# Order of the first loads, and the place of one GpSimd split, in a fused attention and mixture-of-experts block

### What does this kernel compute?

```python
mod = (_silu(c) @ wmod).reshape(2, 6, 1, -1)          # c: 2 x 128, wmod: 128 x 768
sa, ca, ga, sb, cb, gb = (mod[:, k] for k in range(6))
ga = (2 * (ga >= 0) - 1) * maximum(abs(ga), 0.25)     # gb likewise
h = layernorm(x) * (1 + ca) + sa                      # x: 2 x 1024 x 128, f32
x = x + ga * attention(h)   # a local, a top-10% sparse, a memory and a prediction head, then @ warboss_w + b
h = layernorm(x) * (1 + cb) + sb
# 8 shared experts (w1_s, w3_s: 8 x 128 x 64; w2_s: 8 x 64 x 128) and the best 2 of 8 routed experts
gs = silu(einsum('bsd,ndf->nbsf', h, w1_s)); us = einsum('bsd,ndf->nbsf', h, w3_s)
shared = einsum('nbsf,nfd->bsd', gs * us, w2_s) / 8
x = x + gb * (0.5 * shared + 0.5 * routed)
```

### What does the change do?

The sync engine issues its eight small transfers ahead of the two of x instead of behind them. GpSimd waits for `weights` ahead of the split of the shared weights.

```diff
@@ sync
             for b in range(B):
                 sp.dma_start(cT[:, b:b + 1], column(io["L0_c"][b])).then_inc(q["l_c"], 16)
+            for dst, src in small[0::3]:
+                sp.dma_start(dst, src).then_inc(q["l_small"], 16)
             for b in range(B):
                 sp.dma_start(x_sb[:, NT * b:NT * b + NT, :], x_v[:, NT * b:NT * b + NT, :]).then_inc(q["l_x"], 16)
-            for dst, src in small[0::3]:
-                sp.dma_start(dst, src).then_inc(q["l_small"], 16)
@@ gpsimd
             pool.tensor_tensor(gb, g_abs, g_sign, ALU.mult).then_inc(q["gb_done"], 1)
 
+            pool.wait_ge(q["weights"], 1)
             pool.wait_ge(q["l_ws"], 48)
             pool.tensor_copy(w13sb[:, 0, :, :], w13s).then_inc(q["s_hi"], 1)
             pool.wait_ge(q["s_hi"], 1)
```

### What did one profiled run look like?

The page is one execution under the profiler, slowest core; times in us unless marked ns, Lnnn a source line. Parts: engine busy times, 40 slices in busy tenths (PEclk is TensorE's granted clock), DMA queues, the critical chain, the costliest instruction groups (busy, mean ns, idle before and its releaser), DMA issues.

```text
span 513.5 us, 7872 instructions
## 1 busy us (share of the span) xinstructions
PE 394.1 (77%) x2266; PEld 254.9 (50%) x2270; DVE 310.9 (61%) x883; ACT 273.4 (53%) x492; POOL 114.9 (22%) x156
## 2 busy tenths in 40 slices
PE   0859899679687419768688989994976869999980
PEld 0637445344343307645446555553854555666660
DVE  3454487787877684758666766775466742343223
ACT  2125367756656734853457888874575214555530
POOL 5420101000000000000344554323000034666430
PEclk9999999898989855969987999999695988999995
DMA  9960000000000000010000111100001041122104
GB/s 180 331 187 0 2 0 1 0 0 0 0 0 1 0 0 2 0 43 1 22 26 25 33 37 36 28 17 21 1 0 41 1 102 32 43 61 63 32 26 128
DMA packets 21857, 19.55 MB, mean 38 GB/s; under 512 B 6124, under 2 KB 17124, under 8 KB 21828
## 3 DMA queue, kind: packets, MB, share of 16 engines
q1 hardware_dynamic: 17472, 12.41, 8.6%
q0 software_dynamic: 3216, 6.21, 5.0%
q10 hardware_dynamic: 1140, 0.57, 0.5%
HBM read 14.06 MB, written 5.11 MB: 37 GB/s over the span
## 4 chain that ended last, share of the span: by engine, by line
PE 35%; DVE 24%; issue 15%; ACT 11%; DVEq 2%; DMA 1%; ACTq 0%; POOL 0%; SPq 0%; POOLq 0%
PE pb L1145 27%; ACT early L484 5%; PE pb L1239 4%; DVE early L801 3%; PE pb L1416 2%; DVE early L789 2%; DVE el L1073 2%; DVE early L840 2%; DVE k L796 2%; DVE s_all L848 1%; DVE kmove L779 1%; ACT el L515 1%; DVE el L1043 1%; ACT silu L593 1%; DVE kneg L781 1%
## 5 line engine op out<-in xcount | busy, mean ns | idle before, releaser
L1145 PE MATMUL pb<-w,et 128*128 x184 | 93.2, 631 | 1.2 <-ACT et L585 1.2
L381 POOL DMA_INDIRECT et<-rows_scratch,rows_from x46 | 45.9, 998 | 203.7 <-DVE rows_to L1028 154.3
L484 ACT ACTIVATE early<-s_all,kneg 128x1024 bf16<-128x1024 f32 (+1 forms) x64 | 73.7, 1151 | 16.9 <-DVE kneg L781 16.6
L1145 PE MATMUL pb<-qk,qs 128*128 128x512 f32 x128 | 66.3, 647 | 17.9 <-ACT el L461 16.7
L1073 DVE TENSOR_TENSOR el<-silu,pb 128x512 f32<-128x512 f32 x46 | 31.4, 682 | 70.0 <-ACT silu L593 70.0
L1145 PEld LDWEIGHTS pb<-w,el 128*128 128x128 f32 x368 | 47.3, 195 | 41.5 <-issue 41.5
L1145 PE MATMUL pb<-w,el 128*128 x368 | 51.8, 285 | 13.8 <-ACT el L598 8.3
L388 POOL DMA_INDIRECT y_scratch<-et,rows_to x46 | 45.2, 982 | 54.2 <-DVE et L1081 48.1
L1239 PE MATMUL pb<-ident,el 128*128 128x128 f32 x256 | 39.9, 307 | 10.6 <-DVE el L905 10.3
L1145 PEld LDWEIGHTS pb<-w,et 128*128 128x128 f32 x184 | 32.8, 199 | 28.2 <-issue 26.9
L593 ACT ACTIVATE silu<-pb 128x512 f32<-128x512 f32 x46 | 27.4, 596 | 34.9 <-PE pb L1145 34.5
(11 more groups left out here) (233 smaller groups left out, 644.9 us busy)
## 6 DMA issues: line engine op xcount, KB each, us to landing
w<-in_L_ffn_w_e_dram SPq DMA_DIRECT2D x2, 2048.0 KB, 11.3
x_sb<-y_scratch SPq DMA_DIRECT2D x16, 128.0 KB, 2.5
x_sb<-in_L_attn_x_dram SPq DMA_DIRECT2D x2, 512.0 KB, 6.2
rows_scratch<-x_sb SPq DMA_DIRECT2D x4, 256.0 KB, 2.7
out_dram<-x SPq DMA_DIRECT2D x8, 128.0 KB, 1.9
et<-rows_scratch,rows_from POOLq DMA_INDIRECT x46, 2.9
y_scratch<-et,rows_to POOLq DMA_INDIRECT x46, 2.3
silu<-in_L_ffn_w_s_dram SPq DMA_DIRECT2D x2, 256.0 KB, 4.9
```

The lines of the kernel that those rows point to most:

```text
L381: pool.indirect_dma_start(out=rows_in[:, n % 4, :], out_offset=None, in_=rows_d[b], in_offset=bass.IndirectOffsetOnAxis(ap=rows_from[:, b, ...
L484: act.activation(ajunk, s_all[:, t, :], ACT.Sign, bias=col(kneg, t * 4 + r), accum_out=col(kcount, t) if r == 3 else ksum[:]).then_inc(q[" ...
L1145: return pe.matmul(out, lhsT, rhs, start=start, stop=stop)
```

### What were the times without the change?

| | before |
|---|---|
| time, median of 3 runs | 511.46 us (510.93 to 515.92) |
| the profiled execution: its time, its span | 515.24 us, 513.5 us |
| busy share of PE, DVE, ACT, POOL | 77%, 61%, 53%, 22% |
| issue of x on the sync engine | from 1.72 us, for 1.05 us |
| its eight small transfers | issued from 2.82 us to 8.53 us |
| last fold product read by DVE | 23.94 us |
| first normalised tile begins | 29.94 us |
| 31 to 58 us, the loop over the tiles | PE busy 25.38 us, DVE 9.91 us |

### What was predicted before the run?

A serial path in the first 30 us was taken to reach the end nearly whole, the loop behind it keeping TensorE busy; +1.4 - 1.9 + 2 = +1.5 us, forecast 512.5 us, no change within 1%, range 508.8 to 516.

### What happened to the run time?

| | before | after |
|---|---|---|
| time, median | 513.15 us (510.75 to 515.94) | 515.84 us (513.3 to 521.53) |
| the profiled execution: its time, its span | 515.24 us, 513.5 us | 517.47 us, 515.7 us |

A forecast was written before the change was run, and what follows sets the result against it.

The forecast's parts named there:

- its sum of +1.5 us: Serial path of the first 30 us: +1.4 - 1.9 + 2 = +1.5 us, with an uncertainty of about 3 us.
- Small weights sooner, little of it collected: TensorE's first transpose: small transfers land at 10 to 11 us instead of 13.56, a gain mostly not collected.
- x later, the fold later: Start of the fold: x lands at 12 to 13.5 us, fold starts at 19 to 20.6; 0.6 to 2.2 us lost.
- The scaling undisturbed: VectorE's scaling of the folded weights: two multiplications take 0.49 us instead of 2.39, so 1.9 us come back.
- The split now beside the normalisation: First normalisation on VectorE: GpSimd's split, some 3.2 us long, may hold it up; 1 to 3 us lost, 2 taken.

### Why was the prediction right: the late x costs under 2 us, and the split costs about as much at its new place as at its old one?

- **The outcome.** 512.5 us was forecast, within 1% and with a range of 508.8 to 516; measured were 515.84 us and a ratio of 1.0043, or 2.2 us more. The small change and its terms were right; the sign was only leaned to, since the forecast gave its sum of +1.5 us an uncertainty of about 3. That the median lies inside the range, 0.16 us under its upper end, is luck: the three runs that the forecast started from had their median 1.7 us under that of twenty, and the forecast figure stood only 1.0 us over that start, where its own sum said 1.5. The ratio, taken side by side, is the firmer measure.
- **Small weights sooner, little of it collected: right.** It was said that they would land at 10 to 11 us instead of 13.56; TensorE began at 9.87 us. The Trainium skill, page "DMA: Bandwidth & Descriptors", section "Queues, rings and completion order", says that each DMA engine takes the descriptors of a ring in their order. By that rule the small ones gain from standing ahead of x. The trace agrees in direction, with 13.56 us behind x and 9.87 ahead of it, but 2.47 of these 3.69 us come from the issue alone (the last small transfer is issued at 5.48 us instead of 7.95); from its issue to TensorE's first transpose it takes 4.39 us instead of 5.61, and no run separates the order in the ring from the rest of the traffic.
- **x later, the fold later: right.** x was to land at 12 to 13.5 us and the fold to start at 19 to 20.6; they did at 12.97 and 20.16 us, against 9.64 and 18.41 before. The forecast took 1.4 us for this term, the trace shows 1.75. With GpSimd's split moved behind the last normalised tile and the small transfers first, the fold began at 19.54 us; with the biases and the copies of the transposed weights then also put ahead of the statistics of x, it began at 14.50 us and the kernel ran at 0.9886 of the time before, so it is the program order on VectorE and ScalarE that ties the fold to x, not the fold's own work.
- **The scaling undisturbed: right, slightly under-sized.** 1.9 us were forecast from 2.39 us against 0.49; the stretch from the last product to the first normalising operation shrank from 6.00 to 3.86 us, by 2.14. Most of the difference is a one-row multiplication that ran beside the cast (0.45 us, now 0.28). With the split moved behind the last normalised tile and nothing else changed from the kernel before, the kernel took 0.9960 of the time before, about 2.1 us less.
- **The split now beside the normalisation: right in size, not whole in its cause.** It was said that the normalising operations would be held up like the multiplications, for 1 to 3 us, and 2 was taken. The second and third normalising operations took 1.13 and 2.74 us instead of 0.33, TensorE waited 2.11 us for the second tile, and the stretch to the first projected rows grew from 7.56 to 9.85 us, by 2.29. The forecast counted the split alone, 3.2 us long; the third operation ended at 33.57 us, 0.54 us behind the subtraction and 0.07 behind the zero fill that GpSimd runs next. So about 0.5 of the 2.29 us is a term that the forecast did not have.
- **The main cause of the measured loss.** It is the later x, which the move of the split does not pay back. The statistics of x began 3.33 us later and the fold 1.75 us later, while the move took 2.14 us off the scaling of the folded weights and put 2.29 us on the normalisation. GpSimd's new wait alone, with x first as before, gave a ratio of 1.0001: its gain and its cost cancel. That the split costs about 2 us at either place is shown by moving it behind the last normalised tile, where VectorE has no normalising operation left: the ratio was 0.9960 (0.9935 to 0.9984) with x first, and 0.9980 (0.9954 to 1.0007) with the small transfers first, in place of 1.0001 and 1.0043. Between these two kernels the fold began 1.06 us later (18.48 and 19.54 us), which is the price of the late x where x did not land as late as in the run of the whole change.
- **What the forecast did not see.** In the rows the two halves do not add up. The times do not settle it: the order alone gave 1.0012 (0.9982 to 1.0042), the wait alone 1.0001 (0.9973 to 1.0028), both 1.0043 (1.0023 to 1.0062), and the uncertainty of the first two together covers the gap. With the order alone the next stage began 0.04 us later than before, with the wait alone 0.60 us sooner, with both 1.75 us later. With the order alone, the late fold leaves VectorE waiting just when the split runs, so that the split costs 1.3 us instead of 2.1; the wait takes away a cost that the order had already made smaller. About 1.2 of the 2.3 us of the gap are not of this kind, but differences between single executions: in the run of both, x landed 0.65 us later than with the order alone, and with the wait alone TensorE's first products ended some 0.6 us sooner.
- **The engine interference behind two of the terms.** In these traces the multiplications, the normalising operations and a small copy, which only read and write SBUF, were held up while GpSimd's cast or subtraction ran, and VectorE operations that read PSUM passed at 0.13 to 0.29 us, but for one that stood behind a held copy (the last section has operations in SBUF that were not held). The Trainium skill, page "SBUF — State Buffer", section "Who interferes with whom", says that the two engines share one pair of SBUF ports under an exclusive lock, that VectorE contends for it with two SBUF inputs if GpSimd's instruction reads SBUF, and in a two-port mode with any, and that whichever comes first blocks the other for its whole instruction. The trace agrees for both kinds. The second normalising operation, with one tile of SBUF as input, ended 0.05 us after the cast (30.87 and 30.82 us), and the third 0.07 us after the fill, which only writes. The multiplication of 2.19 us, with two inputs from SBUF, lay over the subtraction of 2.12 and ended at 27.97 us, 0.33 us before the fill behind it ended, and the next one took its usual 0.28 us beside that fill. That the normalising operations run in a two-port mode is not shown by the profile.

### What carries over to other kernels?

In this kernel, moving an operation of GpSimd that is off the critical path gained time only where VectorE had no SBUF-to-SBUF work on that path at the new place: look at what VectorE runs in the window where it will land, not only at the window that it leaves, and count the GpSimd instructions that follow it at once. Loads that come sooner are worth nothing while the program order of an engine puts their users behind a load that comes later; change the order of the waits together with the order of the transfers. Two edits that touch the same stall are priced together, since the first may have taken away what the second was to bring.

### What did the runs show of the hardware that was not expected?

- With only the order of the transfers changed, a copy of eight columns (128x8) from SBUF to SBUF took 1.59 us beside GpSimd: it began at 25.50 us, the subtraction ended at 26.60 and GpSimd's fill of a 128x512 tile at 27.07, and the copy at 27.09. So it lasted until a fill that reads nothing was over as well, like the third normalising operation of the kernel after. In the kernel after, the copy took 0.16 us.
- A multiplication with two inputs from SBUF was not held by that fill. In the kernel before (first row from the timeline; second row the multiplication alone, over 28.0 to 28.05 us):

```profile
27.77 0.53 POOL L365 MEMSET qs<- 128x512 f32 x1
```

```profile
27.90 0.28 DVE L713 TENSOR_TENSOR w<-el,gate_rows 128x128 f32<-128x128 f32 x1
```

- Not every operation that stays in SBUF is held. With only the order changed, a reciprocal of 16 columns (0.25 us) ran beside the subtraction unhindered. In the kernel after, three VectorE operations on 128x256 in SBUF took 0.40, 0.38 and 0.42 us, one behind the other, all within GpSimd's 1.39 us operation on the second gate row (19.18 to 20.57 us). GpSimd's next operation, of the same size, took 0.86 us, so it may be GpSimd that waited there; what sets these cases apart was not tried.
- The first products of the tile loop run at about half the speed of the later ones, and when they speed up varies. Timeline of the kernel before, and then of the one with the small transfers first and the split behind the last normalised tile:

```profile
34.59 1.91 PE L1145 MATMUL pb<-wrow,hs 128*128 128x256 f32 x4
...
36.29 1.06 PE L1145 MATMUL pb<-wpr,gelu 65*128 65x128 f32 x4
...
38.99 1.03 PE L1145 MATMUL pb<-wrow,hs 128*128 128x256 f32 x4
...
39.86 0.61 PE L1145 MATMUL pb<-wpr,gelu 65*128 65x128 f32 x4
```

```profile
33.51 1.74 PE L1146 MATMUL pb<-wrow,hs 128*128 128x256 f32 x4
...
35.09 0.61 PE L1146 MATMUL pb<-wpr,gelu 65*128 65x128 f32 x4
```

  The same four products take 1.91 us and, an iteration later, 1.03. In the second kernel the speed-up comes before the products with `wpr` (0.61 us instead of 1.06), so its first iteration is 0.6 us shorter. In the kernel before, the granted clock reads 1.00 in every microsecond from 30 to 41 us, so that column does not show the difference; its cause was not tried. TensorE had stood idle for 6.72 us before the first tile there.
- The moment at which x lands differs between kernels with the same order of transfers, each traced once: its statistics began at 12.97, 12.32, 12.36 and 12.47 us. A landmark behind a transfer carries some 0.6 us of this.
